# Two packed attention stages: operand rows staged head by head in device memory, and the value products of two key tiles issued together

### What is the reference?

```python
# layer 0
q = (x @ Wq / scale).reshape(B, N, H, G, C).transpose(0, 3, 2, 1, 4)   # H = 8, G = 4, C = 8
k, v = split(x @ Wkv)                                                   # 8 heads of 8 features
attn = softmax(einsum('bghnc,bhsc->bghns', q, k))
o = einsum('bghns,bhsc->bghnc', attn, v).reshape(B, N, D) @ Wp + bp
x = layernorm(x + o)
# layer 2
q, k, v = x @ Wqkv.T, split into 16 heads of 16 features
ctx = softmax(einsum('gqd,gkd->gqk', q, k) * norm) @ v
x = layernorm(x + ctx @ Wproj.T + bproj)
```

### What does the change do?

Behind the projections of each sequence, SyncE now stores the operand rows into two arrays in device memory, head by head, with the parts of one head next to each other. A unit's rows are then loaded from there with 6 transfers in l0a and 4 in l2a. The stores of sequences 0 to 2 and the first four units' loads are issued in the projection stage, the stores of the last sequence in the attention stage. The value products of steps 0 and 1 follow the scores of step 2, and those of the last two steps follow the scores of step 0 of the next unit; with two steps a unit (l2a) there is only the latter. The probabilities have four buffers instead of two, the output tile OT moves out of the lent space, and zeroing MX and VA moves from VectorE in the attention stage to GpSimd in the projection stage.

```diff
--- before.py
+++ after.py
@@ -345,10 +345,13 @@
                 e.wait_ge(w_ready, n_split)
                 core.load_raw(e, next_raw)
                 if ahead is not None:
-                    e.wait_ge(ahead.set, ahead.n_set)
-                    e.wait_ge(fm_lo, 3)
-                    for u in range(4):
-                        ahead.load(e, u)
+                    for b in range(B - 1):
+                        e.wait_ge(fm_lo, (b + 1) * len(tiles))
+                        ahead.store(e, b)
+                        if b == 1:
+                            e.wait_ge(ahead.set, ahead.n_set)
+                            for u in range(4):
+                                ahead.load(e, u)
 
             @block.gpsimd
             def _(e):
@@ -445,10 +448,11 @@
 
 
 
-    def __init__(self, big, q, k, heads, hd):
+    def __init__(self, big, q, k, heads, hd, stacks):
         core = self.core = big.core
         self.q, self.k, self.hd = q, k, hd
         self.hg = heads // 2
+        self.Qs, self.Ks = stacks
         self.QA = big.sb("QA", [P, 4, S], F32R)
         self.KA = big.sb("KA", [P, 4, self.hg, S], F32R)
         self.keep = big.sb("keep", [P, 1])
@@ -458,8 +462,13 @@
         self.made = big.sem("made")
         self.set = big.sem("set")
         self.n_set = 2 * self.hg + 2
-        self.q_count = 16 * 6
-        self.k_count = 16 * 6 * self.hg
+        self.q_count = 16 * 2
+        self.k_count = 16 * 2 * self.hg
+        self.MX = big.sb("MX", [P, 2, 4, P])
+        self.VA = big.sb("VA", [P, 4, TPB, 32 if heads == 4 else 64])
+        self.stacked = [big.sem(f"stacked{b}") for b in range(B)]
+        self.n_stacked = 16 * 3 * (2 + (1 if self.hg == 2 else 2))
+        self.zeroed = big.sem("zeroed")
 
     def prepare(self, e):
 
@@ -468,6 +477,13 @@
         for n in range(2):
             e.affine_select(out=self.pick[:, n, :], in_=self.pick[:, n, :], compare_op=ALU.not_equal, fill=1.0,
                             base=-(GROUP * n + ROWS), pattern=[[-1, 2]], channel_multiplier=1).then_inc(self.made, 1)
+        e.memset(self.MX[:], 0.0).then_inc(self.zeroed, 1)
+        e.memset(self.VA[:], 0.0).then_inc(self.zeroed, 1)
+        e.wait_ge(self.zeroed, 2)
+        ones = self.VA[:, :, :, self.hd:self.hd + 1] if self.hg == 2 else \
+            self.VA[:].rearrange("p r t (g c) -> p r t g c", g=2)[:, :, :, :, self.hd:self.hd + 1]
+        e.memset(ones, 1.0).then_inc(self.zeroed, 1)
+        e.wait_ge(self.zeroed, 3)
 
     def fill(self, e):
 
@@ -486,23 +502,30 @@
             one = self.pick[:, 1, 0:1]
         e.tensor_scalar(self.keep[:], one, -1.0, 1.0, ALU.mult, ALU.add).then_inc(self.set, 1)
 
+    def store(self, e, b):
+
+        for half in range(2):
+            i = 2 * b + half
+            for to, tiles in ((self.Qs, self.q), (self.Ks, self.k)):
+                if tiles is self.k and self.hg == 2 and half:
+                    continue
+                rows, at = (64, b) if tiles is self.k and self.hg == 2 else (P, i)
+                heads = rows // self.hd
+                for n, part in enumerate((0, 0, 1) if tiles is self.q else (0, 1, 0)):
+                    e.dma_start(to[heads * at:heads * at + heads, n],
+                                tiles[part][0:rows, at, :].bitcast(F32)).then_inc(self.stacked[b], 16)
+
     def load(self, e, u):
 
-        b, h = divmod(u, 8)
-        i, r = divmod(u, 4)
+        e.wait_ge(self.stacked[u // 8], self.n_stacked)
+        span = ROWS // self.hg
         for j in range(2):
-            for n, part in enumerate((0, 0, 1)):
-                at = GROUP * j + 16 * n
-                e.dma_start(self.QA[at:at + 16, u % 4, :].bitcast(F32),
-                            self.q[part][32 * r + 16 * j:32 * r + 16 * j + 16, i, :].bitcast(F32)).then_inc(self.q_in[u % 4], 16)
-            for n, part in enumerate((0, 1, 0)):
-                at = GROUP * j + 16 * n
-                if self.hg == 1:
-                    e.dma_start(self.KA[at:at + 16, u % 4, 0, :].bitcast(F32),
-                                self.k[part][32 * r + 16 * j:32 * r + 16 * j + 16, i, :].bitcast(F32)).then_inc(self.k_in[u % 4], 16)
-                for v in range(self.hg if self.hg == 2 else 0):
-                    e.dma_start(self.KA[at + 8 * v:at + 8 * v + 8, u % 4, v, :].bitcast(F32),
-                                self.k[part][8 * h:8 * h + 8, b, :].bitcast(F32)).then_inc(self.k_in[u % 4], 16)
+            at, head = GROUP * j, self.hg * (2 * u + j)
+            e.dma_start(self.QA[at:at + ROWS, u % 4, :].bitcast(F32),
+                        self.Qs[head:head + self.hg].rearrange("a n x s -> (a n x) s")).then_inc(self.q_in[u % 4], 16)
+            for v in range(self.hg):
+                e.dma_start(self.KA[at + span * v:at + span * (v + 1), u % 4, v, :].bitcast(F32),
+                            self.Ks[u if self.hg == 2 else head].rearrange("n x s -> (n x) s")).then_inc(self.k_in[u % 4], 16)
 
 
 def attention_phase(core, tag, ops, V, O, heads, hd, o_at, residual_bias, next_raw):
@@ -532,15 +555,13 @@
         return 0 <= u < NU
 
     with Phase(core, tag) as ph:
-        PT = core.lend(f"{tag}_PT", [P, 2, 4, S], F32, 0)
-        OT = core.lend(f"{tag}_OT", [P, 2, S], F32, 16384)
-        VA = ph.sb("VA", [P, 4, TPB, 32 if G == 4 else 64])
-        MX = ph.sb("MX", [P, 2, 4, P])
+        PT = core.lend(f"{tag}_PT", [P, 4, 4, S], F32, 0)
+        OT = ph.sb("OT", [P, 2, S])
+        VA, MX = ops.VA, ops.MX
         RI = ph.sb("RI", [P, 4, 4])
         SM = ph.ps("SM", [P, 2, 2, S])
         ST = ph.ps("ST", [P, 3, S])
         PV = ph.ps("PV", [P, S])
-        zeroed = ph.sem("zeroed")
         va_ready = ph.sem("va_ready")
         sm_ready = ph.sem("sm_ready")
         mx_done = ph.sem("mx_done")
@@ -554,7 +575,6 @@
         ri_done = ph.sem("ri_done")
         o_done = ph.sem("o_done")
         bias_done = ph.sem("bias_done")
-        zero_v = ph.sem("zero_v")
         bias_n = core.n_bias
         n_st = 4 * NS
 
@@ -658,8 +678,8 @@
             n = u * n_st + 4 * s + a
             e.wait_ge(st_ready, n + 1)
             if a == 0:
-                need(e, pv_step, u * NS + s - 1)
-            e.activation(PT[:, s % 2, a, :], ST[:, n % 3, :], ACT.Exp).then_inc(exp_done, 1)
+                need(e, pv_step, u * NS + s - 3)
+            e.activation(PT[:, (u * NS + s) % 4, a, :], ST[:, n % 3, :], ACT.Exp).then_inc(exp_done, 1)
 
         def pe_pv(e, u, s):
             if not live(u):
@@ -672,7 +692,7 @@
                 j, v, kt = part(a, s)
                 va = VA[:, u % 4, kt, 0:32] if G == 4 else VA[:, u % 4, kt, 32 * j:32 * j + 32]
                 col = 2 * j + a // 2
-                mm = e.matmul(PV[32 * col:32 * col + 32, :], va, PT[:, s % 2, a, :], start=(s == 0), stop=(s == NS - 1),
+                mm = e.matmul(PV[32 * col:32 * col + 32, :], va, PT[:, (u * NS + s) % 4, a, :], start=(s == 0), stop=(s == NS - 1),
                               tile_position=(0, 32 * col))
             mm.then_inc(pv_step, 1)
 
@@ -684,13 +704,13 @@
             @block.sync
             def _(e):
                 core.load_raw(e, next_raw)
+                ops.store(e, B - 1)
                 for u in range(4, NU):
                     need(e, st_ready, (u - 3) * n_st)
                     ops.load(e, u)
 
             @block.gpsimd
             def _(e):
-                e.wait_ge(zeroed, 1)
                 for u in range(NU):
                     i, r = divmod(u, 4)
                     need(e, pv_step, (u - 3) * NS)
@@ -723,12 +743,6 @@
 
             @block.vector
             def _(e):
-                e.memset(MX[:], 0.0).then_inc(zero_v, 1)
-                e.memset(VA[:], 0.0).then_inc(zero_v, 1)
-                e.wait_ge(zero_v, 2)
-                ones = VA[:, :, :, hd:hd + 1] if G == 4 else \
-                    VA[:].rearrange("p r t (g c) -> p r t g c", g=2)[:, :, :, :, hd:hd + 1]
-                e.memset(ones, 1.0).then_inc(zeroed, 1)
                 for kind, u, i in plan:
                     if kind == "max":
                         dve_max(e, u, i)
@@ -753,7 +766,12 @@
                                     pe_turn(e, u)
                                 else:
                                     pe_max(e, u + 1 + x // NM, x % NM)
-                        pe_pv(e, u if s else u - 1, s - 1 if s else NS - 1)
+                        if s == 0:
+                            pe_pv(e, u - 1, NS - 2)
+                            pe_pv(e, u - 1, NS - 1)
+                        elif s == 2:
+                            pe_pv(e, u, 0)
+                            pe_pv(e, u, 1)
 
 
 
@@ -2144,7 +2162,8 @@
             q = [big.sb("q_hi", [P, 8, S], F32R), big.sb("q_lo", [P, 8, S], F32R)]
             k = [big.sb("k_hi", [P, 4, S], F32R), big.sb("k_lo", [P, 4, S], F32R)]
             V = big.sb("V", [P, 8, TPB, 32])
-            ops = Operands(big, q, k, 4, 8)
```

(6 more changed lines are left out.)

### What did one profiled run look like?

How to read it: one execution, slowest core, us unless ns; L and a number is a source line. 1 busy time by engine, 2 the same in 40 slices (tenths; PEclk the granted TensorE clock), 3 DMA queues, 4 the chain that set the end, 5 groups by cost and what they waited for, 6 DMA issues and landing times. The chain is left out here.

```text
span 2189.8 us, 28259 instructions
## 1 busy us (share of the span) xinstructions
PE 1814.9 (83%) x9270; PEld 1162.1 (53%) x9270; DVE 1511.4 (69%) x2514; ACT 886.4 (40%) x1972; POOL 327.7 (15%) x574
## 2 busy tenths in 40 slices
PE   5599999995988989899981788998897978738898
PEld 4233333334776866566650533344685656527786
DVE  3588888866666655666545488787545699987676
ACT  2266666674442432233321246565433332204321
POOL 0100000004031025200008120001324000005001
PEclk9599999998898989999995879899998998867899
DMA  3011111101000046112112112221000011011000
GB/s 110 14 32 31 32 31 32 31 14 58 18 2 7 1 167 272 54 59 64 59 51 66 38 33 51 51 52 60 17 1 6 3 17 19 9 34 56 6 15 20
DMA packets 92594, 92.86 MB, mean 42 GB/s; under 512 B 50721, under 2 KB 72737, under 8 KB 90530
## 3 DMA queue, kind: packets, MB, share of 16 engines
q1 hardware_dynamic: 88066, 78.27, 13.1%
q0 software_dynamic: 4384, 12.78, 1.8%
HBM read 45.02 MB, written 20.81 MB: 30 GB/s over the span
## 5 line engine op out<-in xcount | busy, mean ns | idle before, releaser
L596 DVE TENSOR_REDUCE l0a_MX_s<-l0a_SM 128x2 f32<-128x1024 f32 x256 | 302.5, 1224 | 61.5 <-PE l0a_SM L585 61.2
L662 ACT ACTIVATE l0a_PT<-l0a_ST 128x512 f32<-128x512 f32 x512 | 268.1, 604 | 175.5 <-PE l0a_ST L654 175.4
L654 PE MATMUL l0a_ST<-l_QA_s,l_KA_s 50*128 50x512 f32 x512 | 178.6, 477 | 28.0 <-ACT l0a_PT L662 28.0
L662 ACT ACTIVATE l2a_PT<-l2a_ST 128x512 f32<-128x512 f32 x256 | 136.7, 604 | 105.6 <-PE l2a_ST L654 105.5
L654 PEld LDWEIGHTS l0a_ST<-l_QA_s,l_KA_s 50*128 50x128 f32 x512 | 72.5, 187 | 197.0 <-ACT l0a_PT L662 137.0
L596 DVE TENSOR_REDUCE l2a_MX_s<-l2a_SM 128x2 f32<-128x1024 f32 x128 | 151.5, 1220 | 34.8 <-PE l2a_SM L585 34.1
L1726 PE MATMUL l3a_sc<-l3a_PRD_s,ident 128*128 128x256 f32 x512 | 136.6, 433 | 45.7 <-DVE l3a_PRD_s L1780 45.7
L585 PE MATMUL l0a_SM<-l_KA_s,l_QA_s 48*128 48x512 f32 x512 | 138.1, 447 | 37.4 <-DVE l0a_VA_s L731 27.3
L1726 PEld LDWEIGHTS l3a_sc<-l3a_PRD_s,ident 128*128 128x128 f32 x512 | 111.6, 221 | 67.9 <-DVE l3a_PRD_s L1780 49.1
L1337 PE MATMUL l1e_UG<-l1e_wall_s,l1e_XTb_s 128*128 x312 | 140.3, 592 | 0.0
L675 PE MATMUL l0a_PV<-l0a_PT,l0a_VA_s 128*32 128x512 f32 x1024 | 138.1, 612 | 0.1
(11 more groups left out here) (482 smaller groups left out, 4271.4 us busy)
## 6 DMA issues: line engine op xcount, KB each, us to landing
l1e_wall_s<-l_w SPq DMA_DIRECT2D x8, 1536.0 KB, 19.4
l_gathered<-l1e_zero_s SPq DMA_DIRECT2D x1, 4992.0 KB, 18.1
l1e_Xg_s<-l_gathered SPq DMA_DIRECT2D x39, 128.0 KB, 2.2
l_results<-l1e_Yb_s SPq DMA_DIRECT2D x39, 128.0 KB, 1.7
l_QA_s<-l_q_hi_s SPq DMA_DIRECT2D x128, 32.0 KB, 1.9
l_KA_s<-l_k_hi_s SPq DMA_DIRECT2D x256, 16.0 KB
l2x_QA_s<-l2x_q_hi_s SPq DMA_DIRECT2D x128, 32.0 KB, 2.0
l2x_KA_s<-l2x_k_hi_s SPq DMA_DIRECT2D x128, 32.0 KB, 1.9
```

The lines of the kernel that those rows point to most:

```text
L596: e.tensor_reduce(to, SM[:, number["max", u, i] % 2], AXX, ALU.max).then_inc(mx_done, 1)
L654: e.matmul(ST[:, n % 3, :], KA[rows, u % 4, v, kt * P:(kt + 1) * P], QA[rows, u % 4, :], start=True, stop=True, tile_position=(GROUP * j, ...
L662: e.activation(PT[:, s % 2, a, :], ST[:, n % 3, :], ACT.Exp).then_inc(exp_done, 1)
```

### How fast was the old version?

| what | value |
| --- | --- |
| median of 3 runs | 2189.2 us (2186.81 to 2205.63) |
| the profiled execution: its own time, its span | 2191.07 us, 2189.8 us |
| busy in the span: TensorE, VectorE, ScalarE | 83%, 69%, 40% |
| l0a, 300 to 400 us: TensorE, VectorE, ScalarE busy | 91.70, 83.31, 68.19 us of 100 |
| l2a, 1340 to 1370 us: TensorE, VectorE, ScalarE busy | 24.98, 23.68, 17.47 us of 30 |
| granted TensorE clock, 60 to 100 us, 100 to 120 us, 300 to 400 us | 0.50, 0.97, 1.00 |

### What did the forecast say?

It took SyncE's issues to bound l0a's start and l2a, with the engines' own order taking over in l2a after the change. -15 (l0a's start) + 21 (l0a) + 10 (l2a) = +16, so 2205 us, range 2150 to 2232.

### Did it help?

Run time went up by 4.0%.

The changed kernel takes 2277.42 us (median; 2274.80 to 2290.28) against 2189.32 us: 1.0398 times as long, with an interval of 1.0333 to 1.0462. It is slower by 4%. The profiled execution's span is 2274.1 us, 84.3 us more than the 2189.8 us of before.

The account below looks back on a forecast made before the run.

Parts of the forecast that it names:

- no change over 1%: Whole kernel: time within 1% of before, chance 0.39, against 0.25 for faster and 0.36 for slower by over 1%.
- the order of work gets worse: Units of l0a and l2a: pairs leave VectorE and ScalarE dry; 13.5 us a unit, +21 us, and about 7.9 us, +10 us.
- a unit was priced at the full clock throughout: l0a: 0.65 us more a unit, times 32, is +21 us; no fall of the clock was included.
- the start of l2a: Start of l2a: the sum had no term for the new stores' issue there.
- the start of l0a: Barrier where all engines wait for SyncE: some 13 us earlier, and 2 us more from the moved zeroing, -15 us.
- SyncE's limit in l2a: l2a: SyncE's 12 issues fill a 7.58 us unit; with 4 that limit is gone, but the engines' order takes over.
- The other side that was named: l0a keeps 12.83 us, l2a falls to about 6.9 us: 2153 us; chance of faster by over 1% 0.25.

### Why was the prediction wrong?

The forecast was 2205 us in a range of 2150 to 2232 us, with no change over 1% as the likeliest case; the kernel took 2277.42 us. **The main cause of the measured 4% is the pairing of the value products.** With the pairing alone on the kernel of before it took 2280.88 us, 1.0379 of before; with everything but the pairing it took 2176.26 us, 0.9888. The pairing costs time in two ways, and the forecast had only one of them: the longer order of work at the full clock, and a clock that falls.

- **Right: the order of work gets worse.** The forecast followed the engines through one unit in order and came to 13.5 us for a unit of l0a and 7.9 us for one of l2a. Measured at the full clock: 13.58 and 7.69 us, against 12.83 and, bound by SyncE, 7.58 us before. Two value products in a row keep TensorE for 1.92 us, while the buffers in front of VectorE and ScalarE are as deep as before; VectorE's idle time ahead of five reductions grew from 0.89 to 1.75 us. Two more buffers of probabilities let the products be put off; they give nobody more work in the meantime. This part is about (13.58 - 12.83) x 32 = 24 us in l0a and, against the mean of 7.47 us an interval, 7 us in l2a. Against the 6.90 us that a unit of l2a takes without pairs and without SyncE's limit it is 25 us there too.
- **Failed: a unit was priced at the full clock throughout.** The sum multiplied a unit's time at 2.4 GHz by 32. In l0a the trace of before had a granted clock of 1.00 over 120 to 480 us, so that looked safe; but it was a property of the old order. After the change the clock in that stretch is 0.91 on average, falling to 0.50 several times within some 50 us, then staying at 1.00 for about 70 us or more. The 31 intervals of l0a took 448.2 us; at 13.58 us each they would be 421 us, and with before's slightly shorter ends about 5 us less: some 27 to 32 us. In l2a it is 261.2 - 31 x 7.69 = 23 us, at a clock of 0.89 from 1350 to 1480 us. These 50 to 55 us are most of the miss. In l2a the sign was there to be read: the trace of before had 0.92 in the same stretch, and units of 9 us and more between others of 6.90 us.
- **How far TensorE's waits are shown to be the reason.** Behind a pair TensorE waits several times in close succession, 0.17 to 0.42 us each in l0a and up to 0.77 us in l2a. When score products were issued twice in those places, so that TensorE had more to do and the pairs stayed, the clock in l2a went from 0.89 to 1.00 and its interval from 8.43 to 7.54 us, and the kernel became faster, 1.0228 of before instead of 1.0398. So in l2a the loss of clock is not fixed to the pairs: more work in the waits takes away most of it. Not all, since a second kernel with the same products in l2a had five falls towards the stage's end. In l0a the same repeats raised the clock from 0.91 to 0.93 only, and more of them to 0.98, at which point the added work cost what the clock gave. There the waits are not all of it: with the most repeats TensorE's listed waits from 120 to 180 us came to 0.7 us and the clock still fell, while in the kernel of before they came to 5.0 us and it stayed at 1.00. What else in the paired order takes the clock down in l0a stays open. The Trainium skill, "TensorE: Matmul & The Clock Gate", section "A second HAM failure mode: psum-queue depth-cycling", tells of a kernel whose TensorE idles briefly between groups of matmuls often enough that the clock swings between its two levels. The trace shows the same swing, with 1.00 and 0.50 in neighbouring stretches, and l2a fits this account; l0a does so only in part.
- **Failed: the start of l2a was not in the sum.** The forecast counted SyncE's issues only at the start of l0a. There it was 20 us for the first reduction (74.17 to 54.29 us) where 15 were forecast, since most loads from device memory took SyncE 0.35 to 0.40 us to issue where 0.65 was assumed. In l2a, however, the stores are 12 of 256 KB for each sequence. Each took about 1.2 us to issue there (about 0.6 us in l0a), with the DMA engines moving 220 GB/s from 1280 to 1300 us; why they took twice as long was not tested. The barrier waited for SyncE, and the stage began 18.9 us later; 18.5 us with all but the pairing, and 2.0 us earlier with the pairing alone.
- **Right, and worth nothing together with the pairing: SyncE's limit in l2a.** The forecast read SyncE's 12 issues as the limit of a unit, 7.58 us, and expected 6.9 us without it if the order is not held up. Without the pairing the new loads brought the interval from 7.47 to 6.85 us, 19 us in all. With the pairing the engines' own order and the falling clock hid this gain: l2a's intervals changed by -19.4 us with the new loads alone, by +24.7 us with the pairing alone and by +29.5 us with both. That is most of why the two halves do not add up: 0.9888 x 1.0379 = 1.0263, and the whole is 1.0398.
- **The other side that was named** (the deeper buffers of probabilities hide the pairs, 2153 us) did not come about: l0a's unit never came down to 12.83 us with pairs in it.

The parts of the measured difference, between the profiled executions of before and after and marked by the copies of the units' output: -21.8 (start of l0a) + 56.0 (l0a) + 18.9 (start of l2a) + 29.5 (l2a) + 1.7 (the rest) = +84.3 us. The forecast had -15, +21, nothing and +10 for the first four.

### What carries over to other kernels?

When a change makes one engine's work come in longer bursts, count how much work the others have buffered for that time: here 1.92 us of value products stood against two tiles of 1.18 us and three of 0.52 us, and more buffers behind the burst did not help. Then ask whether the order leaves TensorE more or longer waits than it had (in l0a up to 0.42 us where 0.2 us was the longest), and price the stage at both clock levels: a clock of 1.00 in the profile belongs to the order that was profiled. A barrier also waits for an engine that only issues transfers, so its issues belong into the sum at every stage that the change touches, not only at the one where the profile showed the wait.

### What was not expected of the hardware?

Issuing the same score products twice made the kernel faster: 2246.37 us instead of 2277.42 us, mostly because TensorE's granted clock in l2a then stayed at 1.00 instead of 0.89 (27.6 us of the stage's time). The fall needs no long idle time: in l0a it came behind waits of 0.17 to 0.42 us, and with still more repeated products it came while TensorE was busy for 3.97 of 4 us. And a second set of value products right behind the first cost 0.86 us, not 1.00 us, counted from the start of a set to the start of the next product (1.86 us for the pair): the saving of issuing them together is real, about 0.14 us, but small against what the other engines lose.
